# Three graph sums over fp16 counts and a y split into three bf16 pieces, in a four-layer GNN and MoE kernel

**Profile.** How to read it: one execution, slowest core, us unless ns; L and a number is a source line. 1 busy time by engine, 2 the same in 40 slices (tenths; PEclk the granted TensorE clock), 3 DMA queues, 4 the chain that set the end, 5 groups by cost and what they waited for, 6 DMA issues and landing times. The chain is left out here.

```text
span 3738.3 us, 42142 instructions
## 1 busy us (share of the span) xinstructions
PE 2920.5 (78%) x12654; PEld 1705.0 (46%) x12655; DVE 1295.4 (35%) x4340; ACT 798.7 (21%) x1995; POOL 1725.8 (46%) x1314
## 2 busy tenths in 40 slices
PE   2344488888999484999899849699949799976991
PEld 1122233434445474444444535344529645555981
DVE  8899900212553624000300253300043400043116
ACT  4899800000000223100100111100024400011223
POOL 2888878854830277880681026585020020013544
PEclk9999999989998597999999855699959899967996
DMA  7989795687983276996898234699500154316994
GB/s 269 288 276 293 237 302 153 170 269 248 305 261 117 83 209 195 353 271 213 276 270 271 94 116 140 191 332 272 169 29 0 47 161 127 104 46 223 338 339 142
DMA packets 424688, 766.24 MB, mean 205 GB/s; under 512 B 158015, under 2 KB 270145, under 8 KB 414548
## 3 DMA queue, kind: packets, MB, share of 16 engines
q1 hardware_dynamic: 294548, 717.01, 54.8%
q0 software_dynamic: 129984, 47.34, 11.0%
HBM read 604.33 MB, written 159.84 MB: 204 GB/s over the span
## 5 line engine op out<-in xcount | busy, mean ns | idle before, releaser
L824 PE MATMUL sum_psum<-abuf,y 128*128 128x512 f32 (+1 forms) x3500 | 1419.6, 566 | 162.1 <-ACT y L755 73.7
L824 PEld LDWEIGHTS sum_psum<-abuf,y 128*128 128x128 f32 x3500 | 628.2, 191 | 934.9 <-issue 859.0
L554 POOL DMA_INDIRECT table_t<-sums,index_from x392 | 616.5, 1573 | 343.5 <-POOLq L2154 120.1
L554 POOL DMA_INDIRECT table_pairs<-sums,index_to x392 | 610.0, 1556 | 190.5 <-issue 120.6
L765 ACT ACTIVATE gathered<-sum_psum 128x512 f32<-128x512 f32 (+1 forms) x84 | 41.0, 540 | 1761.3 <-PE sum_psum L824 1761.3
L824 PE MATMUL sum_psum<-abuf,acc 128*128 128x512 f32 (+1 forms) x700 | 290.0, 577 | 9.1 <-DMA abuf<-table_pairs 9.1
L1501 PE MATMUL m_x_hp<-m_x_xt,m_x_wa 128*128 128x128 f32 (+1 forms) x1720 | 258.2, 302 | 25.8 <-DMA m_x_wb<-in_L_ffn_w_dram 9.2
L1437 POOL DMA_INDIRECT results<-m_x_yo,land_i x178 | 175.7, 987 | 209.0 <-DVE m_x_yo L1552 140.2
L1487 PE MATMUL m_x_yp<-m_x_wb,m_x_h 128*128 128x256 f32 (+2 forms) x860 | 254.1, 429 | 14.8 <-ACT m_x_h L1530 11.0
L434 PE MATMUL merge_psum<-part,acc 128*128 128x6 bf16 x980 | 71.0, 167 | 240.9 <-DVE pass_on L508 151.6
L1431 POOL DMA_INDIRECT m_x_xin<-tokens,gather_i x178 | 174.5, 980 | 171.0 <-issue 88.5
(11 more groups left out here) (380 smaller groups left out, 2997.4 us busy)
## 6 DMA issues: line engine op xcount, KB each, us to landing
abuf<-table_pairs SPq DMA_DIRECT2D x750, 512.0 KB, 4.9
table_pairs<-zero SPq DMA_DIRECT2D x50, 1600.0 KB
table_t<-zero SPq DMA_DIRECT2D x25, 1600.0 KB
abuf<-table_t SPq DMA_DIRECT2D x150, 256.0 KB, 2.6
m_x_wa<-in_L_ffn_w_dram SPq DMA_DIRECT2D x65, 512.0 KB, 5.0
m_x_wb<-in_L_ffn_w_dram SPq DMA_DIRECT2D x65, 512.0 KB, 6.5
abuf<-table_pairs SPq DMA_DIRECT2D x125, 128.0 KB, 2.0
m_x_rows<-results SPq DMA_DIRECT2D x25, 640.0 KB, 9.4
```

Source lines behind the costliest of these rows:

```text
L554: nc.gpsimd.indirect_dma_start(table[:, :], bass.IndirectOffsetOnAxis(ap=index[:, g, j:j + 1], axis=0), k.sums[:, g, j, 0:width], None, co ...
L824: mm = nc.tensor.matmul(k.sum_psum[:, b % 2, f, 0:n], h[:, c, f * P:(f + 1) * P], operand(i % ring, c - q * QUART, n), start=(c == 0), sto ...
```

**Starting point.**

| what | value |
|---|---|
| time, median of 3 | 3743.12 us |
| the profiled execution's own time | 3740.05 us |
| its span | 3738.3 us |
| TensorE busy | 2920.5 us (78%) |
| GpSimd busy | 1725.8 us (46%) |
| VectorE busy | 1295.4 us (35%) |
| ScalarE busy | 798.7 us (21%) |
| mean granted TensorE clock | 0.894 |
| moved by DMA | 766.24 MB, mean 205 GB/s |

**Computes.**

```python
def build_norm(edge_index):                      # layer 1; layer 2 is the same without the loops
    loop = jnp.arange(N, dtype=edge_index.dtype)
    src = jnp.concatenate([edge_index[0], loop])
    dst = jnp.concatenate([edge_index[1], loop])
    deg = jax.ops.segment_sum(jnp.ones(src.shape[0], jnp.float32), dst, num_segments=N)
    dinv = jnp.where(deg > 0, jax.lax.rsqrt(deg), 0.0)
    return (src, dst, dinv[src] * dinv[dst])

def gcn_propagate(W, X, src, dst, norm):
    xw = X @ W
    msg = norm[:, None] * xw[src]
    return jax.ops.segment_sum(msg, dst, num_segments=N)
...
h = gcn_propagate(W0, X, src, dst, norm)         # l1a
h = layernorm(h, ln_g0, ln_b0)
h = jax.nn.relu(h)
h = gcn_propagate(W1, h, src, dst, norm)         # l1b
...
x = x + _L0_gnn_ref(_layernorm(x, axis=-1), src, dst, edge_weight, ...)   # l0a, l0b
x = x + _L0_ffn_ref(...)                                                  # m0, 8 experts
x = x + _L1_gnn_ref(_layernorm(x, axis=-1), edge_index, ...)              # l1a, l1b
x = x + _L1_ffn_ref(...)                                                  # m1, 32 experts
x = x + _L2_gnn_ref(_layernorm(x, axis=-1), L2_gnn_W, edge_index)         # l2
...
x = x + _L3_gnn_ref(_layernorm(x, axis=-1), src, dst, edge_weight, ...)   # l3
```

**Modification.** l0a also takes, tile by tile, the largest count of each source row (`peaks`). l0b ranks the rows whose largest count is over 2048, casts each tile's counts to fp16 and stores them in a new table `table_counts` (2 bytes for each pair of nodes); in the last tile of a block, lanes 64 to 95 hold the rest that fp16 left of the ranked rows. Its ring has 16 slots in place of 20. l1a, l1b and l2 become `half_layer`: it loads five tiles of counts with each DMA into a ring of 8, splits y into three bf16 pieces that add up to it, and multiplies each piece by the fp16 counts. Self loops are products of the pieces with an identity. The pieces of the ranked rows are gathered by a product with `sel` and put into lanes 64 to 95 of the last tile. l1a's normalization and relu move from the start of l1b to the end of each block of l1a. Constants for the ranking are built at the start.

```diff
@@ dense_layer: sync, scalar @@
+                if peaks is not None:
+                    sp.wait_ge(s["peaked"], i - ring + 1)
+                if peel is not None:
+                    sp.wait_ge(s["cast"], i - ring + 1)
...
+        if peel is not None:
+            rare_rows_act(nc, k, act, peel)
+
+        def store(i, b, q):
+            n = columns(b)
+            at = b * NP * CUT + q * P * n
+            act.wait_ge(s["cast"], i + 1)
+            if q == TILES - 1:
+                act.wait_ge(s["given_rows"], b + 1)
+            act.dma_start(peel.table[at:at + P * n].rearrange("(p n) -> p n", n=n), peel.buf[:, i % PEELED, 0:n])\
+                .then_inc(peel.stored[i % PEELED], 16)
+
+        def cast(b, q):
+
+            i, n = b * TILES + q, columns(b)
+            act.wait_ge(loaded[i % ring], 16 * (i // ring + 1))
+            if i >= PEELED:
+                act.wait_ge(peel.stored[i % PEELED], 16 * (i // PEELED))
+            nc.scalar.activation(peel.buf[:, i % PEELED, 0:n], k.abuf[:, i % ring, 0, 0:n, 1], ACT.Copy)\
+                .then_inc(s["cast"], 1)
+            if q == TILES - 1:
+                act.wait_ge(peel.rare_ready, BLOCKS)
+                act.wait_ge(s["cast"], i + 1)
+                nc.scalar.activation(peel.buf[RARE:RARE + 32, i % PEELED, 0:n], peel.rest[RARE:RARE + 32, b * CUT:b * CUT + n],
+                                     ACT.Copy).then_inc(s["given_rows"], 1)
+            if i:
+                store(i - 1, b - (q == 0), (q - 1) % TILES)
+
+        def raise_rows(b):
+            for t in tiles_of(b):
+                act.wait_ge(s["shifted"], 2 * t + 2)
+                e = k.turn[0:height(t), t % 2, :]
+                nc.scalar.activation(e, e, ACT.Exp).then_inc(s["raised"], 1)
         for b in blocks:
             for at, program in aside:
                 if at == b:
                     program.scalar(act)
+            if peel is not None:
+                for q in range(AHEAD):
+                    cast(b, q)
+            if finish == "elu" and b:
+                raise_rows(b - 1)
+            if peel is not None:
+                for q in range(AHEAD, TILES):
+                    cast(b, q)
             act.wait_ge(s["used"], (b + 1) * per_block)
...
@@ dense_layer: vector @@
+        def peak(b, c):
+
+            i = b * TILES + c
+            dve.wait_ge(loaded[i % ring], 16 * (i // ring + 1))
+            nc.vector.tensor_reduce(peaks[:, b, c:c + 1], k.abuf[:, i % ring, 0, 0:columns(b), 1], AX_X, ALU.max)\
+                .then_inc(s["peaked"], 1)
+
...
@@ new functions @@
+def rare_rows_dve(nc, k, dve, link, peel):
+    w = k.ln_work
+    top, flag, rank, off = (w[:, j, :] for j in range(4))
+    before, total, named = peel.psum[:, 0:TILES], peel.psum[:, 32:32 + TILES], peel.psum[:, 64:66]
+    link(nc.vector.tensor_reduce(top, k.peaks[:].rearrange("p b t -> p t b"), AX_X, ALU.max))
+    nc.vector.tensor_scalar(flag, top, float(EXACT), None, ALU.is_gt).then_inc(peel.flagged, 1)
+    dve.wait_ge(peel.flagged, 1)
+    dve.wait_ge(peel.ranked, 1)
+    link(nc.vector.tensor_copy(top, total))
+    link(nc.vector.tensor_tensor_scan(off, top, top, 0.0, ALU.add, ALU.max))
+    link(nc.vector.tensor_tensor(off, off, top, ALU.subtract))
+    link(nc.vector.tensor_tensor(rank, off, before, ALU.add))
+    link(nc.vector.scalar_tensor_tensor(rank, rank, float(RARE + 1), flag, ALU.add, ALU.mult))
+    link(nc.vector.tensor_scalar(rank, rank, -1.0, None, ALU.add))
+    nc.vector.tensor_tensor(k.sel[:], rank.unsqueeze(2).to_broadcast([P, TILES, P]),
+                            k.count[:].unsqueeze(1).to_broadcast([P, TILES, P]), ALU.is_equal).then_inc(peel.chosen, 1)
+    dve.wait_ge(peel.named, 1)
+    link(nc.vector.tensor_copy(off[:, 0:2], named))
+    link(nc.vector.scalar_tensor_tensor(off[:, 2:3], off[:, 0:1], float(P), off[:, 1:2], ALU.mult, ALU.add))
+    for b in range(BLOCKS):
+        first = b * NP if b < BLOCKS - 1 else b * NP * CUT // NARROW
+        nc.vector.tensor_scalar(peel.index[:, b:b + 1], off[:, 2:3], float(first), None, ALU.add).then_inc(peel.indexed, 1)
+    own = slice(RARE, RARE + 32)
+    for b in range(BLOCKS):
+        dve.wait_ge(peel.narrowed, b + 1)
+        nc.vector.tensor_tensor(peel.rest[own, b * CUT:b * CUT + columns(b)], peel.got[own, b % 2, 0:columns(b), 1],
+                                peel.narrow[own, b % 2, 0:columns(b)], ALU.subtract).then_inc(peel.rare_ready, 1)
+def rare_rows_pe(nc, k, pe, peel):
+    flag = k.ln_work[:, 1, :]
+    pe.wait_ge(peel.flagged, 1)
+    nc.tensor.matmul(peel.psum[:, 0:TILES], k.before[:], flag, start=True, stop=True)
+    nc.tensor.matmul(peel.psum[:, 32:32 + TILES], k.ones[:], flag, start=True, stop=True).then_inc(peel.ranked, 1)
+    pe.wait_ge(peel.chosen, 1)
+    for t in range(TILES):
+        mm = nc.tensor.matmul(peel.psum[:, 64:66], k.sel[:, t, :], k.where[:, t, :], start=(t == 0), stop=(t == TILES - 1))
+    mm.then_inc(peel.named, 1)
+def rare_rows_act(nc, k, act, peel):
+    own = slice(RARE, RARE + 32)
+    for b in range(BLOCKS):
+        act.wait_ge(peel.fetched[b % 2], 16 * (b // 2 + 1))
+        if b >= 2:
+            act.wait_ge(peel.rare_ready, b - 1)
+        nc.scalar.activation(peel.narrow[own, b % 2, 0:columns(b)], peel.got[own, b % 2, 0:columns(b), 1], ACT.Copy)\
+            .then_inc(peel.narrowed, 1)
+def rare_rows_pool(nc, k, pool, peel):
+    pool.wait_ge(peel.indexed, BLOCKS)
+    for b in range(BLOCKS):
+        n = columns(b)
+        if b >= 2:
+            pool.wait_ge(peel.rare_ready, b - 1)
+        nc.gpsimd.indirect_dma_start(peel.got[:, b % 2, 0:n, :].rearrange("p n a -> p (n a)"), None,
+                                     peel.pairs[0:TABLE, :].rearrange("(r n) a -> r (n a)", n=n),
+                                     bass.IndirectOffsetOnAxis(ap=peel.index[:, b:b + 1], axis=0))\
+            .then_inc(peel.fetched[b % 2], 16)
...
+def half_layer(nc, k, block, name, table, weight, *, h, src, row_scale, self_loop, add, loads=(), after=None):
+    sem = k.sem
+    s = {n: sem(f"{name}_{n}") for n in ("in", "stats", "link", "normed", "first", "rest", "second", "third", "rare", "rare_h",
+                                         "rare_p", "rare_back", "used", "evacuated", "projected", "taken", "closed",
+                                         "opened", "normal", "refined")}
+    loaded = [sem(f"{name}_loaded{u}") for u in range(RING_HALF)]
+    G, pieces, rest = k.gathered, k.pieces, k.rest
+    blocks = range(BLOCKS)
+    parts = [(b, g) for b in blocks for g in range(TILES // AHEAD)]
+    per_block = TILES // AHEAD
+    given = 16 * len(loads)
+    own = slice(RARE, RARE + 32)
+    @block.sync
+    def _(sp):
+        for held, at in loads:
+            sp.dma_start(held, at).then_inc(s["in"], 16)
+        for i, (b, g) in enumerate(parts):
+            n = columns(b)
+            at = b * NP * CUT + g * AHEAD * P * n
+            if i >= RING_HALF:
+                sp.wait_ge(s["used"], i - RING_HALF + 1)
+            sp.dma_start(k.abuf[:, i % RING_HALF, :, 0:n],
+                         table[at:at + AHEAD * P * n].rearrange("(t p n) -> p t n", p=P, n=n))\
+                .then_inc(loaded[i % RING_HALF], 16)
+    @block.scalar
+    def _(act):
+        if src is not None:
+            serve_root(nc, k, act)
+            act.wait_ge(s["stats"], 1)
+        for c in range(TILES):
+            if src is not None:
+                nc.scalar.activation(h[:, c, :], src[:, c, :], ACT.Identity, bias=one(k.ln_shift, c),
+                                     scale=one(k.ln_scale, c)).then_inc(s["normed"], 1)
+                nc.scalar.activation(pieces[:, 0, c, :], src[:, c, :], ACT.Identity, bias=one(k.ln_shift, c),
+                                     scale=one(k.ln_scale, c)).then_inc(s["first"], 1)
+            else:
+                nc.scalar.activation(pieces[:, 0, c, :], h[:, c, :], ACT.Copy).then_inc(s["first"], 1)
+        def normalize(b):
+            serve_part(nc, k, act, slice(b * SPAN, b * SPAN + len(tiles_of(b))))
+            act.wait_ge(s["opened"], b + 1)
+            for t in tiles_of(b):
+                nc.scalar.activation(k.acc[:, t, :], k.acc[:, t, :], ACT.Identity, bias=one(k.ln_shift, t),
+                                     scale=one(k.ln_scale, t)).then_inc(s["normal"], 1)
+        for b in blocks:
+            if after is not None and b:
+                normalize(b - 1)
+            act.wait_ge(s["used"], (b + 1) * per_block)
+            if b >= 2:
+                act.wait_ge(s["projected"], (b - 1) * SPAN)
+            for f in range(KD):
+                nc.scalar.activation(G[:, b % 2, f, 0:used_columns(b)], k.sum_psum[:, b % 2, f, 0:used_columns(b)],
+                                     ACT.Copy).then_inc(s["evacuated"], 1)
+        if after is not None:
+            normalize(blocks[-1])
+    @block.tensor
+    def _(pe):
+        def project(b):
+            if b == 0 and loads:
```

(165 more changed lines are left out.)

75 lines of the change are left out of this document (62 added, 13 removed).

**Outcome.** The kernel now needs 4.6% less time.

The changed kernel takes 3568.77 us (median of 8 runs, 3561.71 to 3573.88) against 3742.84 us for the kernel before (8 runs, 3732.33 to 3745.54): a ratio of 0.954, 95% interval 0.9528 to 0.9552, 174 us less. The profiled execution took 3568.72 us, with a span of 3567.0 us.

The account below looks back on a forecast made before the run. The prediction took TensorE to bound the three changed sums (l1a, l1b, l2). From 3743 us it took 135 for the layers and 12 at the l1b start, and added 30 in l0b: 3626 us, range 3585 to 3680.

Parts of the forecast that it names:

- That TensorE bounds the layers: In l1a, l1b and l2: TensorE busy 304.70, 301.92 and 295.75 us of 313, 313 and 302.
- What a layer gains, taken as 45 us: In l1a, l1b and l2: 66 us less from products, minus extra products and waits; 45 us each, 135 in all.
- three of them 0.68 us: In l1a, l1b and l2: three bf16 passes per 512-column product, 0.68 us, in place of four f32 passes, 0.90 us.
- 12 us for self loops: In l1a and l1b: 150 extra products of 128 columns for the self loops, about 12 us a layer.
- The products for rare rows: In each of l1a, l1b and l2: 75 extra products of 256 columns, about 8 us.
- the wait for replaced rows: In each of l1a, l1b and l2: waiting for the replaced rows adds about 2 us.
- 12 us back between l1a and l1b: At the l1b start: no more waiting for the whole l1a result, 15.63 us, of which 12 come back.
- The price in l0b, 30 us: In l0b: ranking, fetches and added stores make the stage cost 30 us more.
- 10 us of ranking, 10 of fetches and 10 of stores: In l0b: serial ranking before TensorE's first product, seven 512 KB fetches, 20 MB of stores; about 10 us each.
- That casts of counts to fp16 keep up at 0.59 us a tile: In l0b after the fetches: casts at about 0.59 us and tallies at 0.69 us a tile keep up.
- The way to a slower kernel: Mixed products no faster than 0.3 us each, and stores making l0b DMA-bound by 60 us more: near 3775 us; slower 0.03.

**Why the forecast had the direction right and the size wrong.**

**Main cause of the outcome.** The forecast was 3626 us (3585 to 3680), 117 less than before; 174 less were measured. The sums over counts are bound by TensorE, and each product of 512 columns went from four passes of 226 ns (a block of 50 products took 45.16 us) to three of 217 ns (32.54 us). Over six blocks that is 6 x 12.6 = 76 us a layer. Of the 12.6 us, 2.1 come from the counts now lying side by side (with f32 counts read side by side a block took 43.08 us) and 10.5 from the pass less. The three layers together are 198 us shorter in the trace, and their preparation (maxima, ranking, fp16 counts and their stores) gives 23 us back: with the f32 layers put back and only the preparation kept, the kernel took 3763.63 us, against 3740.68 before and 3568.77 with everything.

**That TensorE bounds the layers: right.** With the third piece left out, a block takes 21.75 us for its 100 instructions, still 217 ns each. With the f32 pairs fetched again beside the counts (279 to 289 GB/s in place of about 80) a block stays at 32.54 us and the kernel at 3561.51 us. What the smaller table saves in traffic is worth nothing measurable.

**What a layer gains, taken as 45 us: the step that failed.** It measured 61.0, 63.3 and 73.8 us in l1a, l1b and l2, 198 where 135 were forecast. Four things make up the difference of 63:
- A bf16 by fp16 pass was priced at the f32 pass's 225 ns, three of them 0.68 us. The new pass is 217 ns, and the f32 pass was slow for a reason of its own: the count lies 8 bytes from the next one. The kernel before, made to read 512 neighbouring f32, took 431 ns an instruction in place of 452, and 3708.01 us against 3738.47. So 0.25 us a product went, not 0.22: 300 x 0.03 = 10 us a layer, 29 in all.
- The last block of 53 columns was left out of the sum. Its 100 instructions of 113 ns became 150 of 27 ns: 11.3 - 4.0 = 7 us a layer, 22 in all.
- 12 us for self loops were taken from l2 too, which has none.
- The self loops were estimated at 12 us; 24 of them take 1.34 us until the projection starts, 8.4 us a layer.

They add up to 70 us. The terms of the forecast themselves give 44 us for l1a and l1b, where 45 were taken. In l1a 2.6 us were lost again, since the last projection now waits 2.98 us for ScalarE, which normalizes meanwhile, in place of 0.41.

The products for rare rows, those with counts over 2048 (about 8 us), and the wait for replaced rows (about 2 us) were sized well: without them the layers were 10 to 12 us shorter. Put together for l2: 75.7 + 7.3 - 8.1 - 1.9 = 73 us, and 73.8 were measured.

The f32 product as four passes is also what the Trainium skill says, in "FP8 and Floating Point Precision", Matmul Precision: true FP32 takes four passes, high and low half against high and low half, and bf16 and fp16 are both raised to the same inner format. This case's traces agree: with its counts read side by side an f32 product took 2 x 431 ns, four times 216, and a bf16 by fp16 pass takes 217.

**12 us back between l1a and l1b: the wait went, but only 5 us came back.** The old wait of 15.6 us for VectorE's rows went, and one of 10.7 us for the first five tiles of counts took its place. Removing a wait uncovered the next one, here the first transfer after a stage begins; l0b's first tile had the same wait before the change, 9.13 us. Nothing was forecast for the splitting of y before the first product of l1a and l2, where 7 us more are waited.

**The price in l0b, 30 us: near in size, partly for other reasons.** The stage ends 25 us later. It was to be 10 us of ranking, 10 of fetches and 10 of stores. Without the guard (all that treats rows with counts over 2048; casts and stores stay), block 0 and five tiles take 55.85 us, as before the change (55.73), so casts and stores alone cost nothing. With the guard the first sum starts 5 to 6 us later after l0a's end, the stretch up to the first projection is 14.1 us longer, and that projection takes 5.90 in place of 3.67 us: 21 to 22 us. The other 3.5 us lie ahead of l0b, in l0a's end, which moves by as much between traces. Of the 14.1 us, 10.8 are waits, 3.73 for the pairs and 7.04 for ScalarE. In the sums around the waits the mean granted clock was 0.91 and 0.94, where it was 0.97 before, and 0.61 in that projection, where it was 1.00. In all, the kernel without the guard took 3510.95 us against 3738.47 before, 228 less in place of 174, so the guard costs about 53 us, 32 of them in l1a, l1b and l2.

That casts of counts to fp16 keep up at 0.59 us a tile was wrong. A cast takes 0.66 us and then waits for the store of six tiles ago to leave its slot (91.3 us of such waits in the stage), 1.75 us a tile in block 0, just under TensorE's 1.81. Such waits are there without the guard too (69.4 us) and cost TensorE nothing. Behind the guard's fetches, where the first cast starts 30 us after the first sum, they are why ScalarE does not catch up, and so have a part in the 7.04 us.

**The way to a slower kernel** (3775 us) needed passes of 0.3 us and 60 us lost to stores. The passes measured 0.217 us. The stage did reach a DMA share of 0.91 and 305 GB/s, and from block 1 on its blocks take 45.25 us, exactly those of before.

**What to carry to other kernels.**

When one factor of an f32 product is exact in 16 bits, splitting the other into three bf16 pieces buys one pass in four (a block of dense f32 took 43.08 us, the split one 32.54); price it by whole blocks on both sides, the short last block and the extra products too. Keep the 16-bit operand dense: the same passes on elements 8 bytes apart cost 631 us, where the new layers had gained 195. Measure what a safeguard costs: here the one for rows with counts over 2048 takes about 53 us. And before more is taken from a stage, look up which engine shares its end: here GpSimd's scatter would stop any gain in l1b below about 200 us.

**What the hardware showed that was not expected.**

- Distance between the elements of the moving operand. For fp16, 8 bytes apart made a pass 453 ns in place of 217 ns (4199.91 us for the kernel, 3568.77 dense), with the granted clock at 1.00 in both blocks. For f32 the same 8 bytes cost only 21 ns of an instruction of two passes, 452 against 431 ns.
- The Trainium skill, in "SBUF — State Buffer", in the box on SBUF cachelines under "Door 1: The DMA port swizzle", says that lines have 16 bytes, that two accesses to a line absorb its latency, and that one can stride up to 8 bf16 for free. Elements 8 bytes apart give two accesses a line, so by it a pass of fp16 would stay at 217 ns. The measurement differs, with 453 ns, and decides. At what distance an fp16 pass begins to slow down is open; only this one was run.
- One issue of an indirect DMA of GpSimd takes 21.18 us right at the start of l1b, where its neighbours take 1.55 us, in the changed kernel as in the four others with its new l1b. In the kernel before, the longest issue of this scatter takes 2.08 us, and with the f32 layers put back behind the same preparation 2.00 us. So it comes with the new layers; its cause stays open.
